# A PSUM bank for the query units, and another place for the last third of the value product

## The edit

It gives the query units a bank of their own (bank 5), counts the ring of score banks by tile and no longer by slot, and puts step 3 of a value group ahead of the slot's scores in TensorE's program in stages 0 and 3. The other engines keep the order of their programs.

```diff
-BANK_T, BANK_O, BANK_Y = 4, 6, 7
+BANK_T, BANK_U, BANK_O, BANK_Y = 4, 5, 6, 7
...
-        def scores_bank(a, slot):
-            return slot % 4 if a.ring == 4 else 2 * (slot % 2)
+        def scores_bank(a, k):
+            return k % 4 if a.ring == 4 else 2 * (k % 2)
...
             def slot(i, n, first, units, tail):
                 item = None if tail else a.back(i, n, units, tail)
+                steps = a.group_steps(i, n, first, tail)
+                for j, g, step in steps:
+                    if m is not None and step == 3:
+                        V(pe, j, g, step)
                 if item:
-                    old = None
-                    k = n - a.ring
-                    while k >= (0 if first else -a.n) and not old:
-                        old = a.back(i, k, units, tail)
-                        k -= a.ring
-                    if old and old[1] == "tile":
-                        pe.wait_ge(reader, 16 * old[0] + old[2] + 1)
-                    elif old:
-                        pe.wait_ge(m.s.un_pre, NT * (old[0] + 1) + old[2] + 1)
-                    elif m is not None and n == 0:
+                    _, kind, k = item
+                    if kind == "unit":
+                        if first and k == 0:
+                            pe.wait_ge(m.s.un_lo, NT)
+                        pe.wait_ge(m.s.un_pre, NT * (i + 1) + k)
+                    elif not first or k >= a.ring:
+                        pe.wait_ge(reader, 16 * i + k + 1 - a.ring)
+                    elif m is not None and k == 0:
                         pe.wait_ge(m.s.un_pre, NT)
-                    bank = scores_bank(a, n)
-                    _, kind, k = item
+                    bank = scores_bank(a, k) if kind == "tile" else BANK_U
...
-                for j, g, step in a.group_steps(i, n, first, tail):
-                    V(pe, j, g, step)
+                for j, g, step in steps:
+                    if m is None or step != 3:
+                        V(pe, j, g, step)
```

More of the change, by code:

```diff
@@ L1212, in slot @@
                         act.wait_ge(s.probs_lo, 16 * i + k - 1)
-                    bank = scores_bank(a, n)
+                    bank = scores_bank(a, k)
                     dst = s.prob[:, prob_ring(a, k), :]
@@ L1219, in slot @@
                     act.wait_ge(m.s.un_mm, NT * (i + 1) + item[2] + 1)
-                    act_squares(act, scores_bank(a, n), item[2] % 2, m.s.un_sq)
+                    act_squares(act, BANK_U, item[2] % 2, m.s.un_sq)
                 if m is not None:
@@ L1672, in slot @@
                 elif item and a is A0:
-                    dve_unit(dve, a, m, NT * (i + 1) + item[2], item[2], bank)
+                    dve_unit(dve, a, m, NT * (i + 1) + item[2], item[2], BANK_U)
                 if not (first and n == 0) and not (tail and n >= 1):
@@ L1680, in slot @@
                     elif prev and a is A3:
-                        dve_unit(dve, a, m, NT * (prev[0] + 1) + prev[2], prev[2], scores_bank(a, n - 1))
+                        dve_unit(dve, a, m, NT * (prev[0] + 1) + prev[2], prev[2], BANK_U)
                 prev = None if (first and n < 2) or (tail and n >= 2) else a.back(i, n - 2, units, tail)
```

## The computation

```python
# layer 3; layer 0 has rope and a mask in place of the norms, and the context alone as keys
kv = concatenate([context, latents], axis=1)              # 512 + 256 keys
q = rms_norm(heads(latents @ Wq), q_norm_w)               # 32 heads of 128
k = rms_norm(heads(kv @ Wk), k_norm_w); v = heads(kv @ Wv)  # 8 heads of 128
probs = softmax(einsum('bhgqd,bhkd->bhgqk', qg, k) / sqrt(128))
out = einsum('bhgqk,bhkd->bhgqd', probs, v) @ Wo
x = x + tanh(g) * out
```

## The kernel as it stood

| what | value |
|---|---|
| time, median of 3 (range) | 1558.26 us (1557.97 to 1559.53) |
| the profiled execution: its own time, its span | 1561.94 us, 1560.1 us |
| TensorE busy, share of the span | 1344.1 us, 86% |
| VectorE | 1109.5 us, 71% |
| GpSimd | 729.6 us, 47% |
| ScalarE | 694.3 us, 45% |
| stretch 1180 to 1280 us (stage 3): busy of TensorE, VectorE, ScalarE; granted clock | 95.26, 78.56, 50.47 us; 1.00 |
| chain that ended last, by engine | PE 59%, DVE 20%, issue 10%, ACT 5%, POOL 4% |

### Profiler output for the unedited kernel

How to read it: one execution, slowest core, us unless ns; L and a number is a source line. 1 busy time by engine, 2 the same in 40 slices (tenths; PEclk the granted TensorE clock), 3 DMA queues, 4 the chain that set the end, 5 groups by cost and what they waited for, 6 DMA issues and landing times.

```text
span 1560.1 us, 24244 instructions
## 1 busy us (share of the span) xinstructions
PE 1344.1 (86%) x7178; PEld 684.7 (44%) x7178; DVE 1109.5 (71%) x2138; ACT 694.3 (45%) x1695; POOL 729.6 (47%) x967
## 2 busy tenths in 40 slices
PE   4988899999999656678778999979999999999868
PEld 2444344444443313345555444434444444444344
DVE  4544788888888685788988433357877877877754
ACT  3221444444443232556667353345545545554321
POOL 2322767776775330034414332155756766756400
PEclk9999899999999866789999999989999999999989
DMA  6010577566665603100002000037775776777830
GB/s 244 14 54 0 102 149 147 119 140 147 143 125 115 146 7 145 71 1 1 1 1 109 27 27 27 1 75 142 142 167 123 150 162 128 155 152 135 145 61 28
DMA packets 380014, 149.31 MB, mean 96 GB/s; under 512 B 352121, under 2 KB 353785, under 8 KB 379442
## 3 DMA queue, kind: packets, MB, share of 16 engines
q1 hardware_dynamic: 378466, 147.96, 42.8%
q10 hardware_dynamic: 1488, 0.59, 0.1%
HBM read 63.58 MB, written 1.05 MB: 41 GB/s over the span
## 4 chain that ended last, share of the span: by engine, by line
PE 59%; DVE 20%; issue 10%; ACT 5%; POOL 4%; DMA 1%; DVEq 0%; ACTq 0%; POOLq 0%
PE PS L632 13%; PE PS L634 12%; PE PS L633 12%; PE PS L834 8%; PE PS L849 6%; DVE arena L1670 3%; DVE arena L1686 3%; PE PS L649 2%; PE PS L855 2%; POOL arena L1362 1%; PE PS L680 1%; DVE arena L1695 1%; POOL arena L1440 1%; PE PS L788 1%; DVE arena L1551 1%
## 5 line engine op out<-in xcount | busy, mean ns | idle before, releaser
L632 PE MATMUL PS<-arena 128*128 128x512 f16 (+6 forms) x1164 | 435.2, 376 | 67.5 <-DVE arena L1826 16.0
L633 PE MATMUL PS<-arena 128*128 128x512 f16 (+6 forms) x1164 | 434.4, 375 | 0.0
L634 PE MATMUL PS<-arena 128*128 128x512 f16 (+6 forms) x1164 | 434.3, 375 | 0.0
L1686 DVE SCALAR_TENSOR_TENSOR arena<-arena 128x512 f16<-128x512 f32 (+1 forms) x256 | 282.3, 1103 | 21.5 <-POOL arena L1440 19.8
L1435 POOL TENSOR_TENSOR arena<-arena 128x1 f32<-128x1 f32 x320 | 137.0, 428 | 254.6 <-DVE arena L1679 253.9
L1216 ACT ACTIVATE arena<-PS,arena 128x768 f32<-128x768 f32 (+1 forms) x192 | 159.1, 829 | 191.5 <-DVE arena L1670 124.9
L834 PE MATMUL PS<-arena 128*128 128x512 f16 x960 | 238.8, 381 | 6.2 <-DMA arena<-arena 5.0
L1362 POOL TENSOR_TENSOR arena<-arena 128x512 f16<-128x512 f32 (+2 forms) x144 | 184.4, 1291 | 77.3 <-ACT arena L1120 41.9
L632 PEld LDWEIGHTS PS<-arena 128*128 128x128 f16 (+3 forms) x1164 | 116.8, 100 | 219.6 <-issue 65.1
L1670 DVE TENSOR_REDUCE arena<-PS 128x1 f32<-128x768 f32 (+1 forms) x192 | 165.2, 861 | 62.2 <-PE PS L634 61.3
L1440 POOL TENSOR_SCALAR arena<-arena 128x512 f16<-128x512 f32 (+1 forms) x256 | 207.2, 809 | 0.1
(11 more groups left out here) (200 smaller groups left out, 1835.4 us busy)
## 6 DMA issues: line engine op xcount, KB each, us to landing
arena<-x_wq SPq DMA_DIRECT2D x16, 1024.0 KB, 6.0
arena<-x_wo SPq DMA_DIRECT2D x16, 1024.0 KB, 6.3
arena<-ctx SPq DMA_DIRECT2D x2, 2048.0 KB, 10.0
arena<-x_wk SPq DMA_DIRECT2D x2, 2048.0 KB, 12.3
arena<-x_wv SPq DMA_DIRECT2D x2, 2048.0 KB, 17.1
arena<-arena SPq DMA_TRANSPOSE x256, 3.7
arena<-f_up SPq DMA_DIRECT2D x1, 4096.0 KB, 13.7
arena<-f_down SPq DMA_DIRECT2D x1, 4096.0 KB, 22.9
```

The source lines that it names most:

```text
L632: pe.matmul(ps, lh, rh, start=first, stop=False)
L633: pe.matmul(ps, lh, rl, start=False, stop=False)
L634: return pe.matmul(ps, ll, rh, start=False, stop=last)
L1686: dve.scalar_tensor_tensor(out=m.split[:, k % 4, 1, :], in0=s.prob[:, prob_ring(a, k), :], scalar=inv[:, k % 4:k % 4 + 1], in1=m.split[:, ...
```

## A guess before measuring

The prediction took TensorE to bound the large attention stages, with only its waits to win: 1558.3 us less 12 net for the units' bank and 3 for both stages' reordering gives 1543 us, range 1532 to 1553.

## Measured

New time over old: 0.9958, so close to no change.

| what | before | after |
|---|---|---|
| time, median of 13 runs (range) | 1559.15 us (1556.06 to 1561.99) | 1552.55 us (1546.33 to 1555.43) |
| ratio, 95% interval | | 0.9958 (0.9946 to 0.997) |
| span of the profiled execution | 1560.1 us | 1553.6 us |
| stage 0, first value matmul to last projection | 350.6 us | 351.4 us |
| stage 3, the same | 441.3 us | 434.4 us |

The account below looks back on a forecast made before the run.

Parts of the forecast that it names:

- TensorE sets the end of the large attentions, and only its waits can be won.: Stage 3: TensorE is busy 95.3 us of 100, VectorE 78.6, ScalarE 50.5; only TensorE's waits can be won.
- A unit in one of two score banks makes the tile two slots later wait: Stage 3: tiles wait until VectorE scales the unit, 2.1 us a body; an own bank wins 15 us in seven bodies.
- Part of it returns as waits for exponentials in the run of seven tiles: Stage 3's seven-tile run: VectorE about 2.5 us a slot against TensorE's 2.3, so the win largely returns; 12 us net.
- The moved third gains 3 us.: Stages 0 and 3: issuing the last third ahead of the scores wins 3 us, after the scores delayed by it.
- scores that come 1.3 us later to VectorE: Rival: scores of 64 groups 0.9 to 1.3 us later, 19 us lost against 15 won, 1562 us; slower has chance 0.06.
- The copy gets more time when the third comes early.: Stage 0: step 4 waits 11.4 us in 13 for the copied output; the early third gives ScalarE 0.65 us more.
- a copy that starts at 306.00 us right behind an exponential: Stage 0: where the copy stands behind a late exponential, ended at 305.91, issuing the third early does nothing.

## Afterwards

### Why the direction was right and the size wrong

The kernel became 6.6 us faster (0.9958, 0.9946 to 0.997); forecast were 15.3 us, 1543 us, with 1532 to 1553 as the range. The median on record lies in the range by half a microsecond, but the gain is less than half of the forecast. The main cause: the change is two changes of opposite sign. A PSUM bank of their own for the query units gives 18.6 us (alone 1538.94 against 1557.54 us, ratio 0.9865). Running the value product's last third ahead of its slot's scores costs 14.6 us (alone 1572.12 us, ratio 1.0092). The ratios multiply to 0.9956. That the direction came out right is in part luck: with the bank worth the forecast 12 us, the 14.6 us of the moved third would have made the kernel slower.

- **TensorE sets the end of the large attentions, and only its waits can be won.** Right for stage 3: all of the gain is there, 441.3 to 434.4 us from the first value matmul to the last projection, and with the bank alone 423.9.
- **A unit in one of two score banks makes the tile two slots later wait, about 2.1 us a body, 15 us in all.** Right, and the size as well. Stage 3 had 11.6 us in 21 such waits, three in each of seven bodies; with a restart of 0.18 us after each that is 15.4 us, and none was left. (The forecast's 8.3 us were read from 320 us of the trace, 1080 to 1400, and divided by the bodies of 300 us. It changes little: one body has 1.58 us in three such waits, 2.1 with the restarts.) The restart is time that the idle column does not show: matmuls of 512 columns start 216 to 217 ns apart while each is recorded with 379 ns, so a late one has lost more than the gap between the records. The Trainium skill's page "TensorE: Matmul & The Clock Gate", section "Wait — 56ns, not 53.3ns?", gives 215.7 ns from start to start for 512 columns at the higher of the two clock levels, and the trace agrees.
- **Part of it returns as waits for exponentials in the run of seven tiles, so 12 us net.** This step failed: nothing returned. With the bank alone the waits for exponentials fell from 7.5 to 4.6 us. The forecast took for granted that a wait for a unit stood at the head of that run, and none did: in the body whose first peak was at 1142.68 us they stood at 1166.80, 1180.73 and 1192.82 us, behind the run, where TensorE's waits were simply lost time. The run itself has the same waits with and without the change of bank: 0.32 and 0.42 us before, 0.34 and 0.42 with the bank alone. Of the 2.9 us of waits for exponentials that went, 1.7 were in the last body, where empty unit slots had put two successive tiles in one bank. The Trainium skill's page "Perfetto Trace Analysis", section "Matmul Optimizations", advises to have all eight PSUM banks in use; the 18.6 us that bank 5, unused by the bodies before, gave agree with it.
- **The moved third gains 3 us.** This step failed worst, in sign: it costs 14.6 us alone, and 10.5 us of stage 3's 434.4 with the bank there. The forecast had the right start of the mechanism among its rivals, scores that come 1.3 us later to VectorE, but spread it over 64 groups at 0.3 us each. Most of it is made in one slot of a body, slot 0. In stage 3, seven tiles without a unit follow from there, and in them VectorE's low half of the probabilities and two instructions of GpSimd take turns, 2.87 us a tile where the forecast had 2.5, while TensorE needs about 2.3 for a slot of scores and one third. VectorE idled 2.99 us ahead of the run's first tile instead of 1.68, the run kept its pace and so stayed 1.3 us late, and the body grew from 55.06 to 56.35 us. With only slot 0's third put back behind its scores, the body was 55.04 us and the kernel 1541.04 us; with only slot 0's third ahead, the body was 56.34 us and stage 3 took 432.2 us, 8.3 more than with the bank alone.
- **The copy gets more time when the third comes early.** Not in that slot. ScalarE converts a unit ahead of the copy, and that unit's transposes still come after the scores, which are now later: step 4, the first part of the projection, waited 0.75 us for the copy, where TensorE had idled 0.17 with the bank alone. Over stage 3 these waits were 6.2 us, with the bank alone 2.1. In stage 0 they rose from 12.7 to 15.0 us, and the stage took 351.4 us against 350.6. The forecast saw a copy that starts at 306.00 us right behind an exponential (whose closing read starts at 305.91 and takes 0.19), said that an early third does nothing there, and still counted a gain.

What stays open: of the 14.4 us between the spans of the changed kernel and of the one with the bank alone, stage 3 has 10.5 and stage 0 0.7; some 2.6 us are behind stage 3, and ahead of stage 0 and between the stages, where both run the same program, 1.3 are lost and 0.7 won. The stretch behind stage 3 was 66.6 to 70.5 us long in the eight profiles, without regard to the change. How the cost divides is known in part. With VectorE's low half cut to 256 of 768 keys in both kernels, the waits for exponentials were gone, those for the copy stayed at 6.2 us, and the change gained 11.2 us in stage 3 instead of 6.9: about 4 us of the moved third's cost go with the exponentials, and about as much stays with the late copy. Both come from the same 1.3 us, so the parts need not add up. The bank alone was not run with VectorE relieved, and no run took GpSimd's work out of the seven tiles, so that the turns of the two engines set the pace of the run is read from the times and not shown by a run of its own.

### What to carry to other kernels

When a ring of buffers is shared by two kinds of work with different latencies, count who waits for which kind, and where in the run the waits stand: here the waits outside the stretch that slower engines bound were won in full. Before moving work of the bounding engine ahead of what feeds another one, look for the stretch where the others are slower than it, and at the first item of that stretch: here a delay of 1.3 us there made the body 1.3 us longer, and delays of the same size in three other slots made it no longer (55.04 against 55.06 us). A result made early helps only when its reader's own program has nothing ahead of it that became late.

### What the runs showed of the hardware

VectorE and GpSimd hold each other up. VectorE's low half (128x768, float32 in, float16 out) takes 1.01 us where GpSimd idles, and 1.18, 1.35, 1.67 or 1.90 us where GpSimd's subtraction of 1.15 us (128x512) is already under way: in all 42 such cases of the changed kernel between 1080 and 1440 us, and in all 42 with the bank alone, it ended 0.81 to 0.82 us after that subtraction, however early it had begun. GpSimd's addition of one column takes 0.19 us alone and 0.80 to 0.91 us beside the low half, and then ends 0.05 us after it. The Trainium skill's page "SBUF — State Buffer", section "Who interferes with whom", says that a VectorE instruction with two SBUF inputs contends with a GpSimd instruction that reads SBUF, over a pair of ports that is locked by one of them at a time; the trace agrees. VectorE's peak, which reads PSUM, stayed at 0.94 to 0.96 us throughout. So the waits for exponentials that the forecast put on VectorE's load alone are in part the turns that both take; how much of them was not measured.

Also not expected was how regular the bodies are: from the second on, those of one kernel differ by 0.01 us or so (0.03 at most), and those with the bank alone and with three of the four thirds moved by 0.02. The granted clock was 1.00 in stage 3 of the kernel before, the changed one and the one with the bank alone, so it has no part in the differences there.
